# Turning the columns of layers 2, 3 and 4 by DMA instead of on TensorE, in a four-layer graph kernel

## The chip, the cores and the metric

One core of a Trainium2 chip runs the whole program. The metric is the device time of one execution in microseconds; the median of three runs of the kernel before is 1961.17 us (1961.09 to 1964.64). The engines are TensorE (PE, with PEld for its weight loads), VectorE (DVE), ScalarE (ACT), GpSimd (POOL) and SyncE (SP), which here issues all transfers.

## The reference

Sixteen graphs of 512 nodes with 256 features pass through four layers, each of the form x = x + layer(relu(layernorm(x))):

```python
h = jnp.maximum(_layernorm(x, axis=-1), 0.0)
x = x + _L0_gnn_ref(h, adj, ...)      # hypergraph convolution, twice
h = jnp.maximum(_layernorm(x, axis=-1), 0.0)
x = x + _L1_gnn_ref(h, ...)           # 8 heads: softmax(q k) + adj + exp(-adj), times v, times W_out
h = jnp.maximum(_layernorm(x, axis=-1), 0.0)
x = x + _L2_gnn_ref(h, adj, w, a)     # exp(leaky(tanh(s_i + s_j))) * adj, normed, times h w
h = jnp.maximum(_layernorm(x, axis=-1), 0.0)
x = x + _L3_gnn_ref(h, adj, W)        # relu([h, adj h / deg] W)
```

Each layer norm's output h (512 nodes in rows) is multiplied by weights, and for that TensorE needs it with the features on the partitions: its columns. They are what the change is about.

## The kernel before

A batch is one graph. Its 512 nodes lie as four row tiles of 128, its 256 features as two column tiles (FD = 2). Products in half precision are made from split values: a value is a f16 high half plus a f16 low half, and `split_product` (L1171) adds high x high, high x low and low x high.

The work of a batch is cut into three stages: F (layer 0, the layer norm of layer 1 and the first pair of q and k), A (attention of layer 1) and B (the output product of layer 1, layers 2 and 3). Part p runs F of batch p, A of batch p - 1 and B of batch p - 2 at once, so there are 18 parts, of which parts 2 to 15 are full. Within a part the work is a set of streams (`STREAMS`, L72), each a list of tasks that is in order; `ORDER` (L108) gives, for each engine, one letter per task, which says the stream whose next task follows. The order of each engine is thus written out by hand, each engine walks it (`walk`, L182), and semaphores tie the engines together. SyncE's list is in order too: a transfer that waits holds up all behind it.

PSUM has four banks that rotate among most products (`claim`, L1163: the use n waits until use n - 4 has been read), three for scores and one for the attention's output.

At the end of layer 0, the columns of h1 are made so: `h1` (L693, ScalarE) writes relu(layernorm) into `hrow` in f32 rows; `turned_rows` (L1252, TensorE) transposes it by f32 transposes into two banks (tasks h1t, four blocks each); `h1t` on ScalarE (L699) copies each bank times 256 into the high half of `cols` in f16; `low_columns` (L985, VectorE) makes the low half from the bank and the high half. `qk`, `v` and `zv` (L1262 to L1283) read `cols`. The same is done for h2 (`hb` into `cols3`, read by `y` and `sb`) and for h3 (`hb` into `cols3`, read by `zp`). The softmax rows of the attention are already turned in another way: ScalarE and VectorE or GpSimd make f16 halves in row form (`pieces`), and `turn` (L455, SyncE) turns each half by one DMA transpose of 128x1024 into `pt`, which `pv` (L1300) reads; `ht` (L446) and `oturn` (L471) turn the incidence matrix and the heads alike.

Tasks named below: score k (S9 is score 9) and pv k, k = 0 to 15, are a pair of heads and a row tile; wo, o2, z, m2, x1, zp, agg are products of four row tiles each; heads p scales the output of a pair; low k is a low half of the softmax rows.

Of the kernel before, what the change touches and what calls it, by code (L numbers as in the profile page):

```python
# [6 lines left out]
F16 = mybir.dt.float16  # L7
# [3 lines left out]
ALU = mybir.AluOpType  # L11
# [4 lines left out]
P = 128  # L16
# [41 lines left out]
def tiles(name, count, behind=None):  # L58

    tasks = []  # L60
    for t in range(count):
        tasks.append((name, t))
        if behind and t:
# [15 lines left out]
          + [("ln2",), ("h1",)] + tiles("h1t", FD)  # L79
# [19 lines left out]
    "B": ("B", tiles("wo", NT, "lnb2_stats") + [("lnb2",), ("h2",)]  # L99
          + tiles("h2t", FD) + tiles("y", NT) + [("sb",)] + tiles("leaky", NT) + tiles("pair_exp", NT)  # L100
          + tiles("o2", NT, "lnb3_stats") + [("lnb3",), ("h3",)] + tiles("h3t", FD) + tiles("zp", NT)
# [17 lines left out]
    "FAB": {
        "sp": ("JJJJXXTTFFFFTTTTTTTTTTTTTTOOBOO"),  # L120
        "pool": ("KWKKKFWGFBWWBBBWBFWBWWFOOFOO"),
        "act": ("VVEVEHVEEQEQJHQJEEEJHJEEHGHEFEQHEQZEQHFEFEFFBZZZFBBHEFEBEBHBBEBHBFBFEBFEBFEHEFHFFFFE"
                "EHFEEFFBFHBBEFEFEFFHEHBBBBFOFFOFOFO"),
        "dve": ("VMVMMVMMMVLQQMMQMMKFBKFBLFKBMMKBBBBBMLMBQMMFQQFFFFFFFFNMMLFBBMMFMBMBBBLFBBBMFFFBFFFF"
                "FBMBMNMBLBBBBBBMMMFFLFMFMBBNFFMFFLFFFFFFFFFBNBBFBBFBBBFF"),
        "pe": ("VVSVSVSQJQSQJSBKJKSJBKKBBPQSZQQSPFPPFSFFFZZZFBBSFBBSBBBPFSFFFPSBBPPBBPSFFPFFPSFFFFSB"
                "BPFFFFBPBFFFFBBPPBPFBBFBFF"),
    },
    "AB": {
        "sp": ("JJJJXXTTFFFFTTTTTTTTTTTTTTOOBOO"),  # L130
        "pool": ("KWKKKFWGFBWWBBBWBFWBWWFOOFOO"),
        "act": ("VVEVEHVEEQEQJHQJEEEJHJEEHGHEFEQHEQZEQHFEFEFFBZZZFBBHEFEBEBHBBEBHBFBFEBFEBFEHEFHFFFFE"
                "EHFEEFFBFHBBEFEFEFFHEHBBBBFOFFOFOFO"),
        "dve": ("VMVMMVMMMVLQQMMQMMKFBKFBLFKBMMKBBBBBMLMBQMMFQQFFFFFFFFNMMLFBBMMFMBMBBBLFBBBMFFFBFFFF"
                "FBMBMNMBLBBBBBBMMMFFLFMFMBBNFFMFFLFFFFFFFFFBNBBFBBFBBBFF"),
        "pe": ("VVSVSVSQJQSQJSBKJKSJBKKBBPQSZQQSPFPPFSFFFZZZFBBSFBBSBBBPFSFFFPSBBPPBBPSFFPFFPSFFFFSB"
                "BPFFFFBPBFFFFBBPPBPFBBFBFF"),
# [3 lines left out]
BANK_USES = {"dn", "m", "u", "w1", "gt", "z", "m2", "x1", "h1t", "qk", "v",  # L141
             "zv", "gz", "wo", "at", "sb", "h2t", "y", "o2", "h3t", "zp", "agg"}
# [46 lines left out]
def gnn_kernel(nc, x, adj, nodemask, W1, b1, gamma, beta, W2, b2, Wqkv, Wout, bout, w, a, W3, out):  # L189
    with ExitStack() as ctx:  # L190
# [3 lines left out]
        def sem(name):  # L194
# [37 lines left out]
        cols = sb("cols", [P, 2, FD, NODES], F16)  # L232
# [74 lines left out]
        by_act = {n: sem(f"{n}_act") for n in ("m", "u", "gt", "z", "m2", "h1t", "qk", "v",  # L307
                                              "zv", "at", "gexp", "sb", "h2t", "y", "h3t", "zp")}
        by_dve = {n: sem(f"{n}_dve") for n in ("dn", "m", "u", "h1t", "h3t", "w1", "z", "m2", "x1", "qk", "v", "max",
                                              "heads", "gz", "y", "h2t", "wo", "o2", "agg")}  # L310
# [13 lines left out]
        h1_done = sem("h1_done")  # L324
        xbias_done = sem("xbias_done")
# [64 lines left out]
        cols3 = hbt[:].rearrange("p f n -> p (f n)").bitcast(F16).rearrange("p (c f n) -> p c f n", c=2, f=FD)  # L390
# [5 lines left out]
        def _(sp):  # L396
# [57 lines left out]

            def turn(b, k):  # L455
# [40 lines left out]
            walk("sp", {("F", "load_adj"): load_adj, ("F", "load_x"): load_x, ("F", "ht"): ht, ("A", "turn"): turn, ("A", "orow"): oturn,  # L496
# [89 lines left out]
        def _(act):  # L586
# [830 lines left out]
```

## Time and profile before

| | |
|---|---|
| median of three runs | 1961.17 us |
| the profiled execution | 1959.52 us |
| its span, first to last instruction | 1957.8 us |
| TensorE busy | 1833.8 us, 94% of the span |
| ScalarE busy | 1474.6 us, 75% |
| VectorE busy | 1405.8 us, 72% |
| GpSimd busy | 788.7 us, 40% |
| DMA queue of the kernel | 215.49 MB, 59.0% of 16 engines' span |
| mean granted clock of TensorE | 0.976 of 2.4 GHz |

The busy shares are means over parts that differ: the first and the last two parts lack whole stages. Which engine bounds a stretch is read from the table by stretches and from the order of time in one part.

### The profile page before, as it was taken

What the parts mean: (1) busy time and instruction counts of PE and PEld (TensorE: products, weight loads), DVE (VectorE), ACT (ScalarE), POOL (GpSimd) and SP (SyncE); (2) the same over time, 40 slices, a digit from 0 to 9 for tenths busy, and PEclk for the clock granted to TensorE, in tenths of its full rate; (3) what the DMA queues carried; (4) which work ended last, traced back from release to release, by engine and by line L of the source; (5) the groups of instructions that cost most, each with busy time, mean ns of one, the idle gap of its engine ahead of it and who ended that gap; (6) DMA issues with size and microseconds to landing.
All of it is one profiled execution on the core that took longest, in us unless ns stands there. A gap on an engine that the chain in (4) does not pass through costs nothing.

```text
span 1957.8 us, 45907 instructions
## 1 busy us (share of the span) xinstructions
PE 1833.8 (94%) x16286; PEld 1257.3 (64%) x16286; DVE 1405.8 (72%) x3452; ACT 1474.6 (75%) x3001; POOL 788.7 (40%) x732
## 2 busy tenths in 40 slices
PE   3679999999999999999999999999999999999866
PEld 2436566676767666676766667676766667676554
DVE  3567776868687786868778686868778686876722
ACT  2467787879778787878869787987878787896822
POOL 1032443534354352535345353434435353534421
PEclk9779999999999999999999999999999999999988
DMA  5036756657575765657576665757566565655730
GB/s 138 30 60 110 150 95 126 112 105 141 98 151 95 142 107 126 111 93 161 95 147 99 130 105 103 148 98 147 95 144 104 116 125 90 156 96 107 119 74 11
DMA packets 706800, 218.41 MB, mean 112 GB/s; under 512 B 669456, under 2 KB 689552, under 8 KB 706576
## 3 DMA queue, kind: packets, MB, share of 16 engines
q1 hardware_dynamic: 706576, 215.49, 59.0%
q8 instruction: 133, 2.18, 0.4%
q14 instruction: 91, 0.75, 0.1%
HBM read 47.62 MB, written 8.39 MB: 29 GB/s over the span
## 4 chain that ended last, share of the span: by engine, by line
PE 69%; ACT 9%; issue 6%; DVE 5%; SPq 5%; DMA 4%; POOL 1%; ACTq 0%; DVEq 0%; POOLq 0%
PE bank L1175 19%; PE psS L1296 7%; PE psO L1314 7%; PE bank L1230 6%; PE bank L1376 5%; PE bank L1323 5%; PE bank L1332 4%; DMA pt<-pieces 3%; PE bank L1248 3%; PE bank L1361 2%; ACT rows L736 2%; SPq L467 2%; PE bank L1258 2%; PE bank L1239 1%; PE bank L1195 1%
## 5 line engine op out<-in xcount | busy, mean ns | idle before, releaser
L559 POOL TENSOR_TENSOR pieces<-rows,pieces 128x1024 f16<-128x1024 f32 x128 | 273.6, 2138 | 396.4 <-ACT pieces L749 396.4
L1006 DVE CUSTOM_DVE_ANT_0 rows<-psS,mbias,escale 128x512 f32<-128x512 f32 x512 | 371.6, 745 | 81.9 <-PE psS L1296 56.2
L736 ACT ACTIVATE rows<-rows,lowest 128x512 f32<-128x512 f32 x512 | 365.9, 719 | 67.0 <-DVE lowest L1006 66.8
L749 ACT ACTIVATE pieces<-rows 128x1024 f16<-128x1024 f32 x256 | 270.2, 1056 | 3.6 <-DMA pt<-pieces 2.1
L1314 PEld LDWEIGHTS psO<-vs,pt 128*128 128x128 f16 x6144 | 205.3, 98 | 51.9 <-DMA pt<-pieces 20.7
L1314 PE MATMUL psO<-vs,pt 128*128 128x64 f16 x6144 | 216.1, 194 | 16.9 <-DMA pt<-pieces 16.6
L1296 PE MATMUL psS<-qk 64*128 64x512 f16 x1536 | 212.4, 382 | 11.8 <-DVE lowest L1006 11.7
L1175 PE MATMUL bank<-cols,wqks 128*128 128x512 f16 x768 | 186.2, 387 | 3.0 <-DVE cols L991 3.0
L553 POOL TENSOR_TENSOR th<-th,adjb 128x512 f32<-128x512 f32 x64 | 82.1, 1283 | 202.5 <-ACT th L766 202.5
L1014 DVE TENSOR_TENSOR pieces<-rows,pieces 128x1024 f16<-128x1024 f32 x128 | 156.8, 1225 | 8.0 <-ACT pieces L749 8.0
L577 POOL TENSOR_TENSOR th<-th,adjb 128x512 f32<-128x512 f32 x64 | 85.7, 1351 | 144.6 <-ACT th L800 144.6
L1175 PEld LDWEIGHTS bank<-cols,wqks 128*128 128x128 f16 x768 | 72.4, 99 | 91.7 <-issue 21.7
L1296 PEld LDWEIGHTS psS<-qk 64*128 64x128 f16 x1536 | 54.6, 94 | 116.3 <-issue 76.6
L1361 PE MATMUL bank<-yz,th 128*128 128x257 f32 x512 | 121.9, 391 | 5.9 <-POOL th L577 5.9
L565 POOL TENSOR_TENSOR opiece<-orow,opiece 128x512 f16<-128x512 f32 x64 | 73.8, 1154 | 131.7 <-ACT opiece L758 131.7
L1376 PE MATMUL bank<-yz,adjb 128*128 128x256 f32 x512 | 119.6, 382 | 0.9 <-ACT hb L818 0.9
L976 DVE SCALAR_TENSOR_TENSOR qk<-bank,wback,qk 128x512 f16<-128x512 f32 x128 | 93.2, 746 | 36.7 <-ACT qk L709 36.6
L1323 PE MATMUL bank<-zs,th 128*128 128x256 f32 x512 | 118.9, 380 | 0.0
L1230 PE MATMUL bank<-w2t,rbuf 128*128 128x256 f32 x512 | 116.9, 387 | 0.9 <-ACT rbuf L680 0.9
L709 ACT ACTIVATE qk<-bank,wback 128x512 f16<-128x512 f32 x128 | 87.0, 680 | 38.4 <-PE bank L1175 37.1
L1083 DVE SCALAR_TENSOR_TENSOR bank<-bank,rdeg,hb 128x256 f32<-128x256 f32 x64 | 31.5, 493 | 114.1 <-PE bank L1376 114.1
L1361 PEld LDWEIGHTS bank<-yz,th 128*128 128x128 f32 x512 | 96.4, 193 | 26.2 <-POOL th L577 6.8
(178 smaller groups left out, 3997.3 us busy)
## 6 DMA issues: line engine op xcount, KB each, us to landing
rbuf<-in_adj_dram SPq DMA_DIRECT2D x16, 1024.0 KB, 6.1
adjb<-in_adj_dram SPq DMA_DIRECT2D x64, 256.0 KB, 3.6
xs<-in_x_dram SPq DMA_DIRECT2D x16, 512.0 KB, 8.2
pt<-pieces SPq DMA_TRANSPOSE x512, 3.3
out_dram<-hb SPq DMA_DIRECT2D x16, 512.0 KB, 3.0
mrow<-in_nodemask_dram SPq DMA_DIRECT2D x16, 64.0 KB, 7.9
th<-in_L_gnn_W_dram SPq DMA_DIRECT2D x2, 512.0 KB, 8.7
adjb<-in_L_gnn_W_qkv_dram SPq DMA_DIRECT2D x4, 256.0 KB, 5.1
```

The costliest lines, as they stand in the source:

```text
L559: pool.tensor_tensor(pieces[:, n % PIECE_SLOTS, 1], rows[:, n % ROW_SLOTS], pieces[:, n % PIECE_SLOTS, 0], ALU.subtract).then_inc(low_done ...
L736: act.activation(rows[:, slot, e, :], rows[:, slot, e, :], ACT.Exp, bias=lowest[:, slot, e:e + 1], scale=-1.0, accum_out=esum[:, p % 2, t, ...
L749: act.activation(pieces[:, n % PIECE_SLOTS, 0], rows[:, n % ROW_SLOTS], ACT.Copy).then_inc(high_done, 1)
L1006: dve.tensor_tensor_reduce(rows[:, slot, e, :], psS[b.nth(2 * PAIR_TILES, g) % 3][:], mbias[:, b.slot], escale[:, b.slot, k % NT:k % NT + ...
L1014: dve.tensor_tensor(pieces[:, n % PIECE_SLOTS, 1], rows[:, n % ROW_SLOTS], pieces[:, n % PIECE_SLOTS, 0], ALU.subtract).then_inc(low_done[ ...
L1175: last = pe.matmul(out_, stationary(i, f), moving(j, f), start=(n == 0), stop=(n == len(steps) - 1))
L1230: last = pe.matmul(out_[:, 0:D], rbuf[:, t, h * P:(h + 1) * P], w2t[:, h, :], start=(h == 0), stop=(h == HD - 1))
L1296: last = pe.matmul(psS[(first + e) % 3][:], qk16[half, 0, i, p, t * P:(t + 1) * P], qk16[half, 1, j, p, :], start=(n == 0), stop=(n == len ...
L1314: last = pe.matmul(to, pt[:, n % TURNED_SLOTS, i, e, j, :], vs[:, j, 2 * p + e, c, :], start=(m == 0), stop=(m == len(steps) - 1))
L1323: last = pe.matmul(out_[:, 0:D], th[:, t, j * P:(j + 1) * P], zs[:, j, :], start=(j == 0), stop=(j == NT - 1))
L1361: last = pe.matmul(out_[:, 0:D + 1], th[:, t, j * P:(j + 1) * P], yz[:, j, 0:D + 1], start=(j == 0), stop=(j == NT - 1))
L1376: last = pe.matmul(out_[:, 0:D], adjb[:, t, j * P:(j + 1) * P], yz[:, j, 0:D], start=(j == 0), stop=(j == NT - 1))
```

## The change

The three transposes on TensorE, with their six PSUM banks, six copies and six low halves per batch, go away. In their place `h1`, `h2` and `h3` on ScalarE end with one copy of all four row tiles times 256 into a f16 high half in row form; `low_columns` on VectorE makes the low half in row form from the f32 rows; and `columns` on SyncE turns each half (128x1024) by a DMA transpose. The column tiles get a new layout (row tile before feature tile), so that `qk` and `sb` read their moving operand in four runs of 128 columns, and the u columns are written in four runs. The halves lie in memory that is free at that time: `hpiece` in `mm`, `hbpiece` in the first two tiles of `th`; hence waits for the last readers (gz ahead of h2, o2 ahead of h3) and for the transfers (`at` and `m` of the next batch). The order of all five engines in a part is written anew.

```diff
-          + [("ln2",), ("h1",)] + tiles("h1t", FD)
+          + [("ln2",), ("h1",), ("h1_low",), ("h1t",)]
...
-        "sp": ("JJJJXXTTFFFFTTTTTTTTTTTTTTOOBOO"),
+        "sp": ("JJJXJXTFTFFTFTTTBTTTTTTTBTTTFOOBOO"),
...
-        cols = sb("cols", [P, 2, FD, NODES], F16)
+        cols = sb("cols", [P, 2, NT, FD, P], F16)
...
+        hpiece = mm[:].rearrange("p t c d -> p (t c d)").rearrange("p (c n) -> p c n", c=2)
+        hbpiece = th[:].rearrange("p t n -> p (t n)")[:, 0:2 * NODES].bitcast(F16).rearrange("p (c n) -> p c n", c=2)
...
+            def columns(high, low, to, source, turned_):
+
+                def turn_columns(b):
+                    if source is hpiece:
+                        sp.wait_ge(ready["w1"], b.nth(4, 4))
...
+                    elif turned_ is h3turned:
+                        sp.wait_ge(ready["y"], b.nth(4, 4))
...
+                        sp.wait_ge(ready["sb"], b.nth(1, 1))
...
+                    elif b.before().exists():
+                        sp.wait_ge(ready["zp"], b.before().nth(4, 4))
...
+                    sp.wait_ge(high, b.nth(1, 1))
+                    sp.sem_inc(sp_went, 1)
+                    sp.dma_start_transpose(to[:, 0].rearrange("p t f n -> p (t f) n"), source[:, 0]).then_inc(turned_, 16)
+                    sp.wait_ge(low, b.nth(1, 1))
+                    sp.sem_inc(sp_went, 1)
+                    sp.dma_start_transpose(to[:, 1].rearrange("p t f n -> p (t f) n"), source[:, 1]).then_inc(turned_, 16)
+                return turn_columns
...
@@ h1 on ScalarE; h2 and h3 likewise @@
-            def h1t(b, f):
-                act.wait_ge(ready["h1t"], b.nth(2, f + 1))
-                act.activation(cols[:, 0, f, :], bank_of(b, "h1t", f), ACT.Copy, scale=COL_SCALE)\
-                    .then_inc(by_act["h1t"], 1)
+                act.wait_ge(h1_done, b.nth(4, 4))
+                act.activation(hpiece[:, 0], hrow[:].rearrange("p t d -> p (t d)"), ACT.Copy, scale=COL_SCALE).then_inc(h1_high, 1)
...
             def h2(b):
                 act.wait_ge(ln_scale["lnb2"], b.nth(4, 4))
+                act.wait_ge(ready["gz"], b.nth(4, 4))
...
+            def low_columns(high, source, piece, done):
+
+                def low_half(b):
+                    dve.wait_ge(high, b.nth(1, 1))
+                    dve.scalar_tensor_tensor(piece[:, 1], source[:].rearrange("p t d -> p (t d)"), COL_SCALE, piece[:, 0],
+                                             ALU.mult, ALU.subtract).then_inc(done, 1)
+                return low_half
...
             def qk(b, p, c):
-                pe.wait_ge(by_dve["h1t"], b.nth(2, 2))
+                pe.wait_ge(h1turned, b.nth(32, 32))
...
-                              lambda part, f: cols[:, part, f, :])\
+                              lambda part, f: cols[:, part, :, f, :])\
```

The orders, as the letters spell them out around the three boundaries (tasks of one engine from left to right):

```
TensorE before: ... wo3 pv0 qk21 S6 zv0 qk30 qk31 S7 pv1 dn pv2 pv3 m0 S8 m1-3 zv1-3 u0 h2t S9 u1 y0 ...
TensorE after:  ... pv0 qk30 S6 qk31 gz3 wo3 pv1 dn zv0 S7 pv2 m0-3 pv3 zv1 S8 zv2 zv3 u0 S9 u1 pv4 S10 y0 ...
TensorE before: ... o23 pv8 S13 gt0 gt1 pv9 gt2 gt3 pv10 S14 z0-3 S15 h3t pv11 m20-23 zp0 ...
TensorE after:  ... o23 gt0-3 pv9 pv10 S14 z0-3 S15 pv11 m20-23 pv12 zp0 ...
TensorE before: ... x13 zp2 zp3 pv13 pv14 agg0 pv15 h1t0 agg1 agg2 h1t1 agg3 qk00 qk01
TensorE after:  ... x13 zp2 zp3 pv13 pv14 agg0 pv15 agg1 agg2 agg3 qk00 qk01
ScalarE after:  ... zv0 m0 high6 m1 m2 m3 h2 zv1-3 exp14 ... z0 exp26 exp27 z1 h3 z2 z3 ... zp0-3 h1 orow0 orow1 orow2 qk00 orow3 qk01
VectorE after:  ... heads0 m_low2 m_low3 max15 max16 max17 h2_low low6 ... z1 z2 z3 h3_low max30 ... ln2 agg0 heads3 h1_low agg1 ...
SyncE after:    adjb0-2 adj adjb3 x turn0 ht0 turn1 ht1 ht2 turn2 ht3 turn3-5 h2 turn6-12 h3 turn13-15 h1 orow0 orow1 store orow2 orow3
```

## Rows read from the trace of the kernel before

**Rows 1.** Table by stretches, parts 2 to 15; its heading names the columns:

```profile
core 0: us, PE busy (x) PEld busy (x) DVE busy (x) ACT busy (x) POOL busy (x), PEclk, DMA share, GB/s
205.66:1777.70 1572.04, 1564.69 (x14197) 1077.68 (x14198) 1206.45 (x2979) 1272.34 (x2604) 685.94 (x631) 1.00 0.64 119
```

**Rows 2.** Timeline of TensorE around h2: start, us, line, tiles, count:

```profile
910.51 0.86 PE L1314 MATMUL psO<-vs,pt 128*128 128x64 f16 x24
...
928.09 1.04 PE L1258 MATMUL bank<-ident,hb 128*128 128x128 f32 x8
929.06 0.82 PE L1296 MATMUL psS<-qk 64*128 64x512 f16 x6
929.82 1.90 PE L1206 MATMUL bank<-htm,mm 128*128 128x512 f16 x8
```

**Rows 3.** Timeline of TensorE from behind o2 to the first zp:

```profile
953.22 0.86 PE L1314 MATMUL psO<-vs,pt 128*128 128x64 f16 x24
...
958.42 0.87 PE L1314 MATMUL psO<-vs,pt 128*128 128x64 f16 x24 [0.96 <-DMA pt<-pieces]
...
959.98 7.17 PE L1230 MATMUL bank<-w2t,rbuf 128*128 128x256 f32 x32
...
967.86 1.09 PE L1258 MATMUL bank<-ident,hb 128*128 128x128 f32 x8
968.79 0.86 PE L1314 MATMUL psO<-vs,pt 128*128 128x64 f16 x24
969.49 0.27 PE L1239 MATMUL bank<-hz,hmat 128*128 128x256 f16 x1
...
973.04 1.46 PE L1175 MATMUL bank<-w3s,hbt 128*128 128x512 f16 x6
```

**Rows 4.** Timeline of TensorE from the last x1 to the first qk:

```profile
979.82 2.75 PE L1175 MATMUL bank<-w3s,hbt 128*128 128x512 f16 x12
...
986.33 0.64 PE L1258 MATMUL bank<-ident,hrow 128*128 128x128 f32 x4
986.80 3.63 PE L1376 MATMUL bank<-yz,adjb 128*128 128x256 f32 x16
990.26 0.60 PE L1258 MATMUL bank<-ident,hrow 128*128 128x128 f32 x4
990.70 1.90 PE L1376 MATMUL bank<-yz,adjb 128*128 128x256 f32 x8
992.43 2.75 PE L1175 MATMUL bank<-cols,wqks 128*128 128x512 f16 x12
```

**Rows 5.** Timeline of ScalarE: h2, h3 and h1 of the same part:

```profile
925.36 2.06 ACT L774 ACTIVATE hb<-xb,nmr,rstd 128x256 f32<-128x256 f32 x4
...
965.75 2.06 ACT L806 ACTIVATE hb<-xb,nmr,rstd 128x256 f32<-128x256 f32 x4
...
983.45 2.07 ACT L696 ACTIVATE hrow<-xs,nmr,rstd 128x256 f32<-128x256 f32 x4
```

**Rows 6.** Timeline of VectorE: low6 and heads3 of the same part:

```profile
928.07 1.22 DVE L1014 TENSOR_TENSOR pieces<-rows,pieces 128x1024 f16<-128x1024 f32 x1
...
986.60 0.69 DVE L1027 TENSOR_TENSOR orow<-psO,einv 128x512 f32<-128x512 f32 x1 [0.18 <-PE psO L1314]
```

**Rows 7.** Groups by form: count, busy us, mean ns, idle ahead:

```profile
L749 ACT ACTIVATE pieces<-rows 128x1024 f16<-128x1024 f32 x256 | 270.2, 1056 | 3.6 <-DMA pt<-pieces 2.1
...
L893 DVE SCALAR_TENSOR_TENSOR wvs<-xb,wscale,wvs 128x1024 f16<-128x1024 f32 x1 | 1.3, 1280 | 0.0
```

**Rows 8.** Instructions of line 467, the transposes from pieces to pt:

```profile
DMA to landing us min/median/max: 3.0/3.3/10.4
```

**Rows 9.** Timeline of TensorE in part 17: h3 and the product behind it:

```profile
1934.75 1.97 PE L1258 MATMUL bank<-ident,hb 128*128 128x128 f32 x8 [6.00 <-ACT hb L806]
1938.13 6.92 PE L1175 MATMUL bank<-w3s,hbt 128*128 128x512 f16 x24 [1.41 <-DVE hbt L991]
```

**Rows 10.** Timeline of TensorE in part 1, behind a long wait:

```profile
172.17 0.87 PE L1314 MATMUL psO<-vs,pt 128*128 128x64 f16 x24 [3.94 <-DMA pt<-pieces]
...
174.16 1.97 PE L1223 MATMUL bank<-ident,rbuf 128*128 128x128 f32 x8
```

More of the change, by code:

```diff
@@ L118 @@
     },
     "FAB": {
[L120 to L127, printed above, removed]
+        "sp": ("JJJXJXTFTFFTFTTTBTTTTTTTBTTTFOOBOO"),
@@ L305, in gnn_kernel @@
         ready = {n: sem(f"{n}_ready") for n in sorted(PRODUCTS)}
[L307 to L310, printed above, removed]
+        by_act = {n: sem(f"{n}_act") for n in ("m", "u", "gt", "z", "m2", "qk", "v",
+                                              "zv", "at", "gexp", "sb", "y", "zp")}
+        by_dve = {n: sem(f"{n}_dve") for n in ("dn", "m", "u", "w1", "z", "m2", "x1", "qk", "v", "max",
+                                              "heads", "gz", "y", "wo", "o2", "agg")}
         mask_done = sem("mask_done")
@@ L324, in gnn_kernel @@
         h1_done = sem("h1_done")
+        h1_high = sem("h1_high")
+        h1_low = sem("h1_low")
+        h1turned = sem("h1turned")
+        h2_high = sem("h2_high")
+        h2_low = sem("h2_low")
+        h2turned = sem("h2turned")
+        h3_high = sem("h3_high")
+        h3_low = sem("h3_low")
+        h3turned = sem("h3turned")
         xbias_done = sem("xbias_done")
@@ L494, in store @@
                 sp.dma_start(out[b.index].rearrange("(t p) d -> p t d", p=P), hb[:]).then_inc(out_stored, 16)
-            walk("sp", {("F", "load_adj"): load_adj, ("F", "load_x"): load_x, ("F", "ht"): ht, ("A", "turn"): turn, ("A", "orow"): oturn,
+            walk("sp", {("F", "load_adj"): load_adj, ("F", "load_x"): load_x, ("F", "ht"): ht, ("A", "turn"): turn,
+                           ("F", "h1t"): columns(h1_high, h1_low, cols[:], hpiece, h1turned),
+                           ("B", "h2t"): columns(h2_high, h2_low, cols3, hbpiece, h2turned),
+                           ("B", "h3t"): columns(h3_high, h3_low, cols3, hbpiece, h3turned), ("A", "orow"): oturn,
                            ("B", "load_adj"): load_adjb, ("B", "store"): store})
@@ L643, in m @@
                 act.wait_ge(binv_done, b.nth(8, 2 * t + 2))
+                if t == 0 and b.before().exists():
+                    act.wait_ge(h1turned, b.before().nth(32, 32))
                 act.activation(mm[:, t, 0, :], bank_of(b, "m", t)[:, 0:D], ACT.Copy,
@@ L783, in sb_ @@
                                    bias=sj8[:, j:j + 1], scale=wback[:, 6:7]).then_inc(by_act["sb"], 1)
-            def h2t(b, f):
-                act.wait_ge(ready["h2t"], b.nth(2, f + 1))
-                if f == 0 and b.before().exists():
-                    act.wait_ge(ready["zp"], b.before().nth(4, 4))
-                act.activation(cols3[:, 0, f, :], bank_of(b, "h2t", f), ACT.Copy, scale=COL_SCALE)\
-                    .then_inc(by_act["h2t"], 1)
             def y(b, t):
@@ L803, in h3 @@
                 act.wait_ge(ln_scale["lnb3"], b.nth(4, 4))
+                act.wait_ge(ready["o2"], b.nth(4, 4))
                 for t in range(NT):
@@ L1250, in x1 @@
                 last.then_inc(ready["x1"], 1)
-            def turned_rows(name, stage, done, source):
-                def rows(b, f):
-                    pe.wait_ge(done, b.nth(4, 4))
-                    out_ = claim(b, stage, name, f)
-                    for t in range(NT):
-                        last = pe.transpose(out_[:, t * P:(t + 1) * P], source[:, t, f * P:(f + 1) * P], ident[:])
-                    last.then_inc(ready[name], 1)
-                return rows
             def qk(b, p, c):
-                pe.wait_ge(by_dve["h1t"], b.nth(2, 2))
+                pe.wait_ge(h1turned, b.nth(32, 32))
                 if not b.before().exists():
```

125 lines of the change are left out of this document (68 added, 57 removed).

## The prediction, made before the run

> **What bounds the kernel now.** I read the stretch table first. From 205.66 to 1777.70 us fourteen full parts run, each with layers 0, 1 and 2/3 of three batches at once, and TensorE is busy for 1564.69 of 1572.04 us at full clock [rows 1]. So a part takes 112.29 us, of which TensorE stands idle for 0.53: nothing else bounds these parts, and a microsecond taken from TensorE's list is a microsecond of the time as long as nothing new makes it wait. DMA is busy for 0.64 of that stretch, ScalarE for 0.81, VectorE for 0.77. Outside the stretch (part 0, part 1, parts 16 and 17, 386 us together) whole stages are missing, and chains between engines set the end.
>
> Then the order of time on TensorE in one part, with the three layer boundaries [rows 2 to 4]. Each boundary has the same shape: the last product of a layer, a layer norm through VectorE, GpSimd and ScalarE, the transposes, the next product. TensorE fills the time with other streams' work, and the length of that fill (the cover) is what the change uses.
>
> **What is removed from TensorE.** The eight transposes of h2 stand from 928.09 to 929.06, 0.97 us [rows 2]; those of h3 from 967.86 to 968.79, 0.93 us [rows 3]; those of h1 in two fours, 0.47 and 0.44 us [rows 4]. Together 2.81 us a part, with their weight loads hidden beside. Fourteen parts: -39.3 us. This is the whole gain on offer where TensorE is the bound.
>
> A rule of the Trainium skill speaks against the change: VectorE: DVE Perf Modes, "The three transpose paths" and "Rules for kernel authors", gives 390 ns for a 128x128 transpose on TensorE and 1309 ns by DMA, and advises TensorE where PSUM will do as the target. By its figures eight blocks would be 3.1 us against 10.5 us (estimates from that page); the rows have 0.97 us on TensorE [rows 2] and 3.3 us to landing by DMA [rows 8], so the ratio is the page's and both are a third of it. With 10.5 us each half would land 7.2 us later than I reckon, at three boundaries and fourteen parts some 300 us more; the measured 3.3 decides.
>
> **What is added.** Six PSUM copies on ScalarE and six low halves on VectorE per part (128x512 each) give way to three copies and three low halves of 128x1024, from SBUF. The nearest rows: the copy of the softmax rows, same shape and types, 1056 ns, and the same three-operand form on 128x1024, 1280 ns [rows 7]. Busy time is thus about even on both engines, and both have a fifth of the part free; cost nothing there, bounds -0.1 to +0.1 us a part. The u columns are now written in four runs of 128 and the moving operands of qk and sb are read in four runs; no row shows a read of that kind on TensorE. The columns are as many, so I take 0; the upper end, twice the time, is a rival below.
>
> Six DMA transposes more per part, each the shape of a `pieces` transpose: 3.3 us to landing [rows 8]. SyncE's list already has 40; it takes the new ones in order, and each waits for the two halves: behind the h2 entry stands turn6, behind h3 turn13, behind h1 the four of the heads. turn6 and turn13 feed pv6 and pv13, each more than 7 us further down TensorE's list, so I cost this at 0, at most the 0.96 us that one pv wait has now [rows 3]. ScalarE's orow2, which waits for a heads transpose, now stands ahead of the first qk copy; score 0 is five products (about 5 us) behind it, which covers it.
>
> **The covers, boundary by boundary.** The cost that matters is lateness at the first product behind each boundary.
>
> h1: from the end of the last x1 (979.82) to the first qk (992.43) are 12.61 us, 11.70 without the two fours [rows 4]; the order between is the old one. Needed: ScalarE's h1 starts 3.63 us in and takes 2.07 [rows 5], the copy 1.06: 6.76. On VectorE heads3 stands ahead of the low half and ends at 986.60 + 0.69, 7.47 in [rows 6]. Low half 1.28: 8.75. Landing 3.3: 12.05. Late by 0.35 us.
>
> h2: from the end of wo3 (910.51) to the old transposes were 17.58 us [rows 2]. The new order puts pv0, three qk and one score ahead of wo3 (0.70 + 3 x 1.38 + 0.76 = 5.6 less) and S9, u1, pv4, S10 in (0.76 + 1.73 + 0.70 + 0.76 = 3.95 more; u1 is its 1.90 less the overlap of 0.17 that its neighbours have): 15.9 us to y0. h2 started at 925.36, 14.85 in [rows 5]; it still stands behind m3, which comes 5.6 + 1.46 us sooner (pv3 and S8 now follow it): 7.8. VectorE's low6 stood 2.71 us behind the start of h2 [rows 5, 6]; h2_low takes its place, with one more maximum (0.7) ahead: 11.2. Plus 1.28 and 3.3: 15.8. On time by 0.1.
>
> h3: from the end of o23 (953.22) to the old transposes 14.64 us [rows 3]. Out go pv8, S13 and the 0.96 us wait (2.42), in come pv11, four m2 (3.55) and pv12 (4.95): 17.2 us to zp0. h3 stood at 965.75, 12.53 in [rows 5]; less 2.42 and, since it now goes ahead of z2, less one z tile (7.11 / 4 = 1.78): 8.3. Plus 2.07 and 1.06: 11.5. z2 and z3 with their low halves come first on VectorE (an estimate, 1.2; between 0 and 1.78): 12.7. Plus 1.28 and 3.3: 17.2. On time to the tenth.
>
> So all three covers are used up to within some tenths. I take 0.65 us of new waiting a part (0.35 for h1, 0.3 for what the semaphores between six more hand-overs and the scatter of landings add), between 0 (landings at the fastest 3.0) and 4.2 (below). Fourteen parts: 9.1 us.
>
> **The ends.** Where nothing covers, as in part 17, the old way needed 3.38 us from the end of h3 to its first product [rows 9]; the new one needs 1.06 + 1.28 + 3.3 = 5.64, so 2.3 us more. It is paid once in part 0 (h1), about once in part 1 (h1), twice in part 17: +9.2 us. Part 16 has h2 and h3 as well, among a whole batch's attention that can cover them; 0, between -4 (two times the transposes at half clock) and +4.6 us (two ends).
>
> Sum: -39.3 + 9.1 + 9.2 = -21.0 us. The profiled execution took 1959.52 us (span 1957.8), which gives 1938.5; the median of the runs is 1.65 us above it, so 1940.
>
> **Rivals.** *The covers are too short, and it gets slower.* The place is the three first products of each part: if the low half lands only 3.3 us after the high one, instead of 3.3 after its own issue, h1 is late by 6.8 + 6.6 - 11.7 = 1.7 us, h2 by 1.6, h3 by 0.9: 4.2 a part, against 2.81 saved. Fourteen parts +19, four ends at +4.3 each +17: 1998. It decides from 2.15 us of lateness a part, where the ends are no longer paid for. Waits of some 4 us would cost more: after one of 3.94 us eight transposes took 1.97 us, against 1.04 at full clock, that is 1.2 for 2.4 GHz [rows 2, 10]. For it: the covers have no slack at all. By the rule of the Trainium skill above (VectorE: DVE Perf Modes) this is the case to expect. Against it: 36 transposes of 3.3 us one after another would be 119 us in a part of 112, so they do overlap. Chance 0.18.
>
> *The gain is eaten by the queue.* SyncE's list stands still at the new entries until the halves are ready, the pt transposes behind them come late, and the waits of pv, at most the idle 0.5 us a part now, grow by about 1.5 us on top of my 0.65: the sum returns to 0, 1961. For it: the largest single idle in the rows of a full part is a pv that waits for pt [rows 3]. Against it: the new entries stand where the halves of the following turn are late as well. Chance 0.14.
>
> *All covers hold and the new orders help parts 1 and 16.* No lateness, ends as reckoned or better: -39.3 + 9.2 and up to 6 off, 1925 to 1931. Chance 0.15.
>
> *It doesn't do what it says:* reads in four runs slow the moving operand. Twice the time of 54 products a part would be some 12 us a part, 2130. Nothing in the rows points to it. Chance 0.03.
>
> **How the numbers follow.** Forecast (1932 to 1955) 0.50, full gain 0.15, eaten 0.14, slower by short covers 0.18, slow reads 0.03. Two in ten outside: range 1925 to 1970, from the case without lateness to the first half of the short covers. A measurement of this kernel tells about 0.2% (4 us) from no change. Faster by more than that 0.66, within it 0.14, slower 0.20.
>
> **What would show it.** Right: the period of the full parts falls from 112.3 to about 110.1 us; no TensorE row with the identity and hb or hrow; waits of under 0.5 us at qk, y0 and zp0, put down to the new DMA; new transposes landing in 3.0 to 3.5 us. Part 17 is 4 to 5 us longer. Wrong: waits of over 2 us at any of the three, a clock under 1.00 in the full parts, pv waits of more than 2 us a part, or qk products that take longer than now (2.75 us for twelve [rows 4]).

## The result, and the profile after

The kernel after takes 1956.03 us in the median of 20 runs (1952.57 to 1961.35), the kernel before on the same chip 1961.99 us. The ratio is 0.9964 with an interval of 0.9956 to 0.9972: faster, inside the range, but by 6 us where 21 were forecast. The profiled execution took 1956.11 us, its span is 1954.1. The profiled execution of the kernel before was 2.5 us under its median, so that the two profiled spans differ by 3.7 us only.

Table by stretches of the kernel after (parts 2 to 15, part 0, part 1, part 16, part 17), columns as in [rows 1]:

```profile
211.75:1764.13 1552.38, 1535.01 (x13860) 1041.26 (x13861) 1197.93 (x2938) 1279.09 (x2562) 697.42 (x631) 1.00 0.75 134
0.00:111.59 111.59, 48.64 (x262) 33.93 (x262) 47.49 (x108) 38.52 (x70) 17.56 (x29) 0.89 0.27 66
111.59:211.75 100.16, 80.17 (x776) 49.27 (x777) 67.15 (x156) 71.68 (x143) 33.52 (x27) 0.87 0.66 113
1764.13:1864.20 100.07, 85.74 (x790) 54.52 (x790) 63.74 (x146) 70.48 (x138) 36.85 (x29) 0.95 0.65 123
1864.20:1954.10 89.90, 45.94 (x215) 33.09 (x214) 21.77 (x57) 22.26 (x40) 16.24 (x18) 0.76 0.18 45
```

The fourteen full parts went from 1572.04 us [rows 1] to 1552.38, that is -1.40 us a part where -2.16 was forecast (-2.81 + 0.65). TensorE's busy time fell by 1564.69 - 1535.01 = 29.7 us, 2.12 a part, and its idle time rose from 0.53 to 1.24 us a part. The other parts together rose from 385.8 to 401.7 us, where +9.2 was forecast: part 0 +3.7, part 1 +2.4, part 16 +5.0, part 17 +4.9. In the kernel before they were, in this order:

```profile
0.00:107.85 107.85, 50.15 (x271) 35.42 (x271) 46.48 (x109) 38.74 (x71) 17.47 (x29) 0.88 0.30 78
107.85:205.66 97.81, 82.93 (x785) 50.44 (x785) 67.18 (x157) 71.41 (x144) 30.16 (x26) 0.89 0.53 93
1777.70:1872.80 95.10, 85.47 (x807) 56.60 (x805) 63.57 (x149) 69.52 (x140) 38.84 (x30) 0.96 0.67 117
1872.80:1957.80 85.00, 50.56 (x230) 37.15 (x230) 22.07 (x59) 22.62 (x42) 16.26 (x18) 0.78 0.12 35
```

Waits of TensorE in the full parts (us in all, times, the longest), first the largest of the kernel before, then those after:

```profile
PE psO L1314 <- DMA pt<-pieces: 5.9, 9, 1.3
```

```profile
PE bank L1211 <- DMA hbt<-th: 12.0, 13, 1.5
PE bank L1211 <- DMA cols<-mm: 6.5, 5, 5.3
PE psS L1322 <- ACT qk L745: 2.0, 2, 1.0
PE psO L1340 <- DMA pt<-pieces: 1.1, 3, 0.6
```

The new transfers (`hbt<-th` for h2 and h3, `cols<-mm` for h1; 5.3 us of the latter belong to the end of part 1) are what it waits for now; the waits of pv for pt have shrunk from 5.9 us to 1.1. The chain of h3 in the part of [rows 3, 5], timeline of TensorE, ScalarE, VectorE and SyncE's queue:

```profile
949.92 1.91 PE L1259 MATMUL bank<-ident,rbuf 128*128 128x128 f32 x16
...
957.95 2.06 ACT L840 ACTIVATE hb<-xb,nmr,rstd 128x256 f32<-128x256 f32 x4
960.04 1.06 ACT L843 ACTIVATE th<-hb 128x1024 f16<-128x1024 f32 x1
...
962.08 1.21 DVE L1027 SCALAR_TENSOR_TENSOR th<-hb,th 128x1024 f16<-128x1024 f32 x1
...
963.38 1.24 SPq L485 DMA_TRANSPOSE hbt<-th  x1
...
968.11 1.47 PE L1211 MATMUL bank<-w3s,hbt 128*128 128x512 f16 x6 [1.23 <-DMA hbt<-th]
```

o23 ends at 949.92. h3 starts 8.0 us later (8.3 forecast), the low half 12.2 (12.7), and the last product ahead of zp ends at 966.88, 17.0 us behind o23 (a cover of 17.2 was forecast). This landing took 4.7 us from the issue, so zp waits for 1.23. The landings of all high and all low halves, least, median, most:

```profile
DMA to landing us min/median/max: 3.0/3.2/5.1
...
DMA to landing us min/median/max: 3.1/3.4/5.0
```

The median transfer lands as one to pt does [rows 8]. What makes the longer waits at zp is the scatter: of the fourteen full parts, the low half of h3 landed 4.3 to 5.0 us after its issue in five, and there zp came 1.0 to 1.7 us late; in the other nine it landed after 3.3 to 3.4 us, and zp was late by less than 0.1. (Late, here and below: further behind the start of the product ahead of it than in the run, described below, that turns the columns on TensorE, where these products are not kept waiting.) What makes some landings longer, the runs do not show. At the ends (timeline of TensorE in part 0, part 16 twice, part 17 twice):

```profile
111.59 4.59 PE L1211 MATMUL bank<-cols,wqks 128*128 128x512 f16 x12 [12.27 <-DMA cols<-mm]
...
1823.80 2.00 PE L1387 MATMUL bank<-yz,th 128*128 128x257 f32 x8 [3.68 <-POOL th L613]
...
1844.62 0.86 PE L1340 MATMUL psO<-vs,pt 128*128 128x64 f16 x24 [3.65 <-DVE orow L1063]
...
1901.02 4.22 PE L1211 MATMUL bank<-wy,hbt 128*128 128x257 f16 x24 [11.29 <-DMA hbt<-th]
...
1933.88 7.40 PE L1211 MATMUL bank<-w3s,hbt 128*128 128x512 f16 x24 [11.69 <-DMA hbt<-th]
```

For h3 in part 17 the old way needed 6.00 + 3.38 = 9.38 us [rows 9]; the new one needs 11.69, 2.31 more, as the prediction had it. Part 16's two waits of 3.7 us are for GpSimd and VectorE, and no transfer of the change is in them. In the second, though, VectorE's heads stand behind the new low half of h3 (1841.74 to 1842.97); in the run below that turns the columns on TensorE the same wait is 2.47 us.

Two things were to be settled. Where did 0.76 us a part of the gain go: to the new orders on TensorE (theory 1) or to slower products beside more transfers (theory 2)? And why do the ends cost 16 us and not 9?

### The profile page after: what moved, and what is told of

The parts are those of the page before. It is cut to its first block, busy times and chain, and to the rows that moved or that the text cites. A ratio compares the mean times of both kernels' runs of the same rounds, so it can differ in the third digit from the quotient of the medians.

```text
span 1954.1 us, 45219 instructions
## 1 busy us (share of the span) xinstructions
PE 1795.5 (92%) x15902; PEld 1212.1 (62%) x15902; DVE 1398.1 (72%) x3404; ACT 1482.0 (76%) x2953; POOL 801.6 (41%) x732
## 4 chain that ended last, share of the span: by engine, by line
PE 66%; ACT 8%; DMA 8%; POOL 5%; issue 5%; SPq 4%; DVE 4%; ACTq 0%; DVEq 0%; POOLq 0%
PE bank L1211 24%; PE psS L1322 7%; PE psO L1340 7%; PE bank L1387 5%; PE bank L1266 4%; PE bank L1349 4%; DMA hbt<-th 3%; PE bank L1284 3%; PE bank L1358 2%; DMA cols<-mm 2%; PE bank L1402 2%; DMA pt<-pieces 2%; PE bank L1259 1%; ACT rows L772 1%; PE bank L1242 1%
## 5 line engine op out<-in xcount | busy, mean ns | idle before, releaser
L595 POOL TENSOR_TENSOR pieces<-rows,pieces 128x1024 f16<-128x1024 f32 x128 | 280.3, 2190 | 453.0 <-ACT pieces L785 453.0
L1211 PE MATMUL bank<-cols,wqks 128*128 128x512 f16 x768 | 190.2, 389 | 19.8 <-DMA cols<-mm 18.7
L1387 PE MATMUL bank<-yz,th 128*128 128x257 f32 x512 | 129.2, 396 | 9.6 <-POOL th L613 9.6
L794 ACT ACTIVATE opiece<-orow 128x512 f16<-128x512 f32 x64 | 38.5, 625 | 98.4 <-DMA ot<-opiece 83.2
L1211 PE MATMUL bank<-w3s,hbt 128*128 128x512 f16 x384 | 95.1, 395 | 19.5 <-DMA hbt<-th 19.5
```

The costliest lines, as they stand in the source:

```text
L595: pool.tensor_tensor(pieces[:, n % PIECE_SLOTS, 1], rows[:, n % ROW_SLOTS], pieces[:, n % PIECE_SLOTS, 0], ALU.subtract).then_inc(low_done ...
L1211: last = pe.matmul(out_, stationary(i, f), moving(j, f), start=(n == 0), stop=(n == len(steps) - 1))
L1387: last = pe.matmul(out_[:, 0:D + 1], th[:, t, j * P:(j + 1) * P], yz[:, j, 0:D + 1], start=(j == 0), stop=(j == NT - 1))
```

## The experiments

Orders are spelled out as tasks where a diff shows them; S is a score. The kernel before was timed again beside each run, with medians of 1961.88 to 1965.23 us; a ratio compares with these, so ratios are safer to compare than times.

**The new orders, with the columns turned on TensorE.**

```diff
-                sp.dma_start_transpose(to[:, 0]..., source[:, 0]).then_inc(turned_, 16)
+                        last = pe.transpose(out_[:, t * P:(t + 1) * P], source[:, t, f * P:(f + 1) * P], ident[:])
...
 TensorE: ... zv(3) h2t(0) h2t(1) u(0) S9 u(1) pv4 S10 y(0) ...   S15 h3t(0) h3t(1) pv11 m2(0-3) pv12 zp(0) ...
```

> The new orders of all engines, with the columns still turned on TensorE (h2t behind zv3, h3t behind score 15, h1t around agg1 and agg2, as in the orders before). Theory 1 (the new orders themselves cost TensorE some 0.7 us of busy time a full part, because products are mixed more finely, o2 above all): a full part of 113.0 us against 112.3 before, no waits at the first qk, y0 and zp0, the time some 10 us above the kernel before, about 1972. Theory 2 (the extra transfers slow TensorE's products and the other transposes): without the transfers the orders cost nothing, a full part of 112.3 us, 1962.

1984.7 us, ratio 1.0095 (1.0078 to 1.0112): slower than either theory had it. Its full parts, from the table by stretches, and TensorE's first wait in them:

```profile
204.78:1794.23 1589.45, 1570.91 (x14197) 1078.12 (x14198) 1203.05 (x2979) 1280.36 (x2604) 686.51 (x631) 1.00 0.65 118
...
PE psS L1287 <- ACT qk L700: 16.0, 13, 2.5
```

TensorE does the same work as before and is busy for 1570.91 us, 6.2 more: 0.44 us a part is the order's, with no new transfer in the run. Most of the rest are the 16.0 us of waiting. In the new order ScalarE's orow(3) stands ahead of the second copy of qk, for which the first score waits, and orow(3) itself waits for a transfer of the heads (ScalarE, end of part 5; that copy follows at 664.59):

```profile
664.05 0.63 ACT L749 ACTIVATE opiece<-orow 128x512 f16<-128x512 f32 x1 [3.26 <-DMA ot<-opiece]
```

With the columns' transfers that wait is 2.0 us. Which products take the 0.44 is seen in the groups by form. First the kernel before, then this run, then after (whole run, busy us and mean ns):

```profile
L1361 PE MATMUL bank<-yz,th 128*128 128x257 f32 x512 | 121.9, 391 | 5.9 <-POOL th L577 5.9
...
L1175 PE MATMUL bank<-wvo,cols 128*128 128x256 f16 x384 | 47.9, 275 | 0.0
L1223 PE MATMUL bank<-ident,rbuf 128*128 128x128 f32 x256 | 37.0, 292 | 11.1 <-ACT rbuf L674 11.1
```

```profile
L1352 PE MATMUL bank<-yz,th 128*128 128x257 f32 x512 | 130.2, 398 | 9.6 <-POOL th L568 9.6
...
L1166 PE MATMUL bank<-wvo,cols 128*128 128x256 f16 x384 | 49.9, 273 | 0.0
...
L1214 PE MATMUL bank<-ident,rbuf 128*128 128x128 f32 x256 | 32.4, 282 | 11.1 <-ACT rbuf L665 11.1
```

```profile
L1387 PE MATMUL bank<-yz,th 128*128 128x257 f32 x512 | 129.2, 396 | 9.6 <-POOL th L613 9.6
...
L1211 PE MATMUL bank<-wvo,cols 128*128 128x256 f16 x384 | 49.9, 273 | 0.0
```

o2 (`yz,th`) costs 8.3 us more, zv 2.0 more, the f32 transposes of gt 4.6 less. A group's time counts the overlap of its last product with the next one at every cut, so it overstates somewhat. With each product counted only until the next one starts, in the full parts alone, o2 went from 100.1 to 105.7 us, zv from 36.8 to 39.6, gt from 27.8 to 24.4; all else together rose by 1.2 us. The new order cuts o2 by S12, pv7, pv8 and S13; in the kernel before it ran in two stretches, cut by pv6 and pv7.

**The transfers, with the old orders.**

```diff
 SyncE:  - ... turn6 turn7 ... turn12 turn13 ... turn15 orow(0) ...
         + ... turn6 h2t turn7 ... turn12 h3t turn13 ... turn15 h1t orow(0) ...
 VectorE, ScalarE, TensorE: the old lists; h2_low, h3_low, h1_low where the row products' low halves stood
```

> Columns turned by transfers, but all five orders as in the kernel before, with the low halves and the transfers set where the row products' steps stood. Theory 1 (the new chain is some 7 to 9 us longer than the one on TensorE and is covered only because the orders were changed): TensorE waits at qk, y and zp for some 3 to 6 us a part together, which is more than the 2.8 us of row products saved, and the run takes 1965 to 2010 us. Rival (the orders' new mixing costs 0.7 us a part and brings nothing, because other work covers the chain anyway): 1938 to 1945 us.

2138.0 us, ratio 1.0891 (1.0874 to 1.0907): theory 1 has the sign, and the loss is far above what it gave. Full parts and waits:

```profile
210.63:1936.05 1725.42, 1586.57 (x13861) 1058.71 (x13861) 1223.63 (x2938) 1287.63 (x2562) 699.88 (x631) 0.96 0.65 121
...
PE bank L1202 <- DMA hbt<-th: 114.8, 28, 5.4
```

8.2 us a part of waiting at y and zp, and the mean granted clock falls to 0.96 in this stretch. TensorE is busy for 51.6 us more than after with the same products, 38 of it in y and zp, which come right behind the waits. o2 takes 122.3 us here and zv 47.9, as before: their cost goes with the order and not with the transfers. So transfers alone lose 175 us, orders alone 20, and only both together gain.

**Six idle transfers in the kernel before.** Each part from 3 to 16 turns `wvs` six times more into a spare tile, at the places of the new transfers; each waits for the landing of the one before.

```diff
+                    sp.dma_start_transpose(spare[:], wvs[:, half].rearrange("p f n -> p (f n)")).then_inc(spare_in, 16)
...
 SyncE: ... turn5 + extra turn6 ... turn12 + extra turn13 turn14 turn15 + extra orow(0) ...
```

> The kernel before with six more DMA transposes of 128x1024 a part, at the places in SyncE's list where the changed kernel has them, from a constant into a spare tile that nobody reads (parts 3 to 16). Theory 1 (the transfers as such cost nothing): 1962, full parts 112.3 us, TensorE's products as long as before. Theory 2: o2 and agg get longer and pv waits for its transposes, some 0.7 us or more a part, about 1972.

1971.0 us, ratio 1.0034 (1.0021 to 1.0047), near what theory 2 expected, but TensorE's products show hardly any of it:

```profile
209.65:1785.32 1575.67, 1566.59 (x14197) 1078.47 (x14198) 1206.57 (x2979) 1272.98 (x2604) 686.93 (x631) 1.00 0.72 131
```

With a DMA share of 0.72 in place of 0.64 TensorE is busy for 1566.59 us against 1564.69, 0.14 us a part. The products are hardly slowed by transfers. What the run loses lies in waits and ends (in the profiled execution, the slowest of the twelve, the ends are 16.8 us longer than before). SyncE is held up here for each first landing, which the change does not do, so I take the 0.14 as the price of six transfers to TensorE's products, and no more can be read from this run.

**No wait for the low half.** Both transfers turn the high half, so what the low half adds to the products is left out.

```diff
-                    sp.wait_ge(low, b.nth(1, 1))
-                    sp.dma_start_transpose(to[:, 1]..., source[:, 1]).then_inc(turned_, 16)
+                    sp.dma_start_transpose(to[:, 1]..., source[:, 0]).then_inc(turned_, 16)
```

> The changed kernel, but both transfers of a boundary turn the high half, so the second leaves right behind the first and waits for no low half (the low halves are still computed, but are not used, so the columns' second parts are wrong); zp on ScalarE waits for the low half of h3 instead. Theory 1 (the waits at the first products come from the length of the chain high half, low half, landing): the second half lands about 1.1 us sooner, the idle time of TensorE falls from 1.24 to some 0.6 us a full part (-9 us) and each of four ends is 1.1 us shorter: about 1943. Theory 2 (they come from the load on the DMA queues, by which landings are late): the load is the same, so the waits stay, 1956.

1948.19 us, ratio 0.9913 (0.9897 to 0.993): 7.8 us under the kernel after by the medians, 10 by the ratios. Full parts:

```profile
215.95:1753.74 1537.79, 1530.76 (x13860) 1041.18 (x13861) 1198.50 (x2937) 1278.34 (x2562) 697.25 (x631) 1.00 0.75 136
```

The low half's transfer now leaves 1.28 us behind the high one's, where after it left 1.80 us behind (h1, median), 1.35 (h2) and 2.19 (h3). With these chains shorter by 0.52, 0.07 and 0.91 us the idle time is back at 0.50 us a part, and the DMA share is that of after. The waits go where the chain got shorter: the first qk is late by 0.05 us on average in place of 0.32, zp by 0.06 in place of 0.54, y by 0.35 in place of 0.44. Landings of 4.2 to 4.7 us still come at h3, and the slack now takes most of them. So the waits come from chains without slack.

4.3 us of busy time went too, 2.0 of it in agg: its last product is counted busy for 0.22 us when qk follows in time, and for its whole 0.38 when qk is late. The ends of the profiled execution are 9.0 us longer than after; why, it does not show.

**o2 in two pairs.**

```diff
- o2(0) S12 pv7 o2(1) pv8 o2(2) S13 o2(3)
+ o2(0) o2(1) S12 pv7 pv8 o2(2) o2(3) S13
```

> The changed kernel with one change in TensorE's order: the four o2 products stand in two pairs again (o20 o21 S12 pv7 pv8 o22 o23 S13), as in the orders before, where the new order parts them by scores and pv. Theory 1: an o2 costs 1.87 us instead of 1.79 on average when something else follows each, so -0.3 to -0.4 us a part, and S13 behind o23 lengthens the cover of h3 by 0.76 us, so part of zp0's waits goes too: 1947 to 1950. Theory 2: the order does not matter, 1956.

1974.69 us, ratio 1.0046 (1.0029 to 1.0064): missed. One wait is new:

```profile
PE psO L1337 <- DVE orow L1060: 13.3, 14, 1.0
```

pv8 now stands right behind pv7, and VectorE's heads(1) has to clear the output bank between them; in the kernel after, o2(1) fills that time. So one of o2's cuts is paid for by a wait that it saves.

**o2 grouped with the bank in mind.**

```diff
- o2(0) S12 pv7 o2(1) pv8 o2(2) S13 o2(3)
+ S12 pv7 o2(0) o2(1) pv8 o2(2) o2(3) S13
```

> The changed kernel with TensorE's eight entries around o2 in the order S12 pv7 o2(0) o2(1) pv8 o2(2) o2(3) S13, so that o2 is cut once and not by every score and pv, with one S and two o2 left between pv7 and pv8 for the heads to clear the output bank. Theory 1 (what TensorE lost is in its products, which run longer where f32 products of o2 alternate with other kinds; o2 went from 7.15 to 7.52 us a part): o2 comes back to about 7.25, with no new wait of pv8 on VectorE, and the run takes some 1950 to 1953 us. Theory 2 (the products run longer because the new transfers take the memory, not because of the order): o2 stays at 7.5 and the run at 1956.

1956.64 us, ratio 0.9966 (0.9952 to 0.9981). o2 is back at 122.1 us by its group, no wait of pv is new, and TensorE's busy time in the full parts is 1532.27 us, 0.2 us a part less than after. But the time of the run is that of after: 3 us is no more than the intervals can tell, and the ends of the profiled run were longer. The cause of o2's growth is shown; a gain from its cure is not.

**More cover at y and zp.**

```diff
- ... S10 y(0) ...  pv5 pv6 ...   pv12 zp(0) x1(0) zp(1) ...
+ ... S10 pv5 y(0) ...  pv6 ...   pv12 x1(0) zp(0) zp(1) ...
```

> The changed kernel with two entries of TensorE's order moved in a full part: pv5 goes ahead of the first y, and the first x1 ahead of the first zp, so that each of the two chains has some 0.7 and 1.8 us more work in front of it. Theory 1 (the 0.40 us before y and the 0.46 us before zp a part are covers that are short by 0 to 1.6 us): both waits go to about 0, the part takes 110.1 us instead of 110.9 and the run some 1944 to 1948 us. Rival (what is moved forward waits itself, for ScalarE's row products of m2 or for the transfer of pt, or the next thing behind becomes late): the waits change their place and the run stays at 1954 to 1958 us.

1956.63 us, ratio 0.9968 (0.9954 to 0.9981): the rival. TensorE's waits in the full parts:

```profile
PE bank L1208 <- DMA cols<-mm: 7.4, 5, 5.3
PE bank L1281 <- DVE mm L993: 5.4, 14, 0.4
...
PE bank L1208 <- DMA hbt<-th: 0.9, 3, 0.6
```

The 12.0 us at y and zp are down to 0.9, and a wait of x1 for the low halves of m2 on VectorE has come up in every part: x1(0), moved ahead of zp(0), now stands 0.4 us too early itself. The stretch takes 1551.67 us, as after, since TensorE's busy time has also grown, from 1535.01 to 1538.06 us.

**The old orders in parts 16 and 17 alone, with transfers.**

```diff
-    "AB": new orders
+    "AB": old orders, with h2t, h2_low, h3t, h3_low set in as above
```

> The changed kernel with the orders of the kernel before in the last two parts (16 and 17) alone, the low halves and the transfers set where the row products' steps stood. Theory 1 (part 16 lost 5 us because the new orders were made for a part that has a front stage in it, and part 16 has none): part 16 gets back some 3 to 5 us, part 17 is as after, 1951 to 1953 us. Rival (part 16 loses the time through the longer chains themselves, which nothing covers without a front stage): no gain, 1956 us or up to 5 us more.

1965.97 us, ratio 1.001 (0.9998 to 1.0022): the rival, and beyond the 1961 us that it allowed. In part 16:

```profile
1820.94 2.76 PE L1208 MATMUL bank<-wy,hbt 128*128 128x257 f16 x12 [8.14 <-DMA hbt<-th]
...
1859.70 1.89 PE L1208 MATMUL bank<-w3s,hbt 128*128 128x512 f16 x4 [6.29 <-DMA hbt<-th]
```

So old order with transfers is worse there by 7 us than new order with transfers; yet the new order alone had lost 4.1 us in part 16 (99.2 us in the first run above, against 95.1). These are single executions: part 16 with the lists of the kernel after took 100.1, 102.3 and 102.5 us in three runs.

**Three columns of 48 back on TensorE:** h1 of the first batch, h2 and h3 of the last.

```diff
+        def on_pe(name, b):
+            return b.index == (0 if name == "h1" else BATCHES - 1)
...
+                        last = pe.transpose(psS[f][:, t * P:(t + 1) * P], source[:, t, f * P:(f + 1) * P], ident[:])
```

> The changed kernel with three column turns of 48 put back on TensorE: h1 of the first batch, h2 and h3 of the last batch, where nothing else is to do while a transfer runs. ScalarE and VectorE copy from two score banks that are idle there. Theory 1 (at these three places the chain of copy, low half and transfer lies bare, 2.3 us each by the prediction; part 0 and part 17 lost 3.7 and 4.9 us): 1947 to 1950 us. Rival (the ends lose the time by the new order of the work or by a slow clock, not by the chain): 1955 to 1957 us.

1950.66 us, ratio 0.9937 (0.9923 to 0.9951). At part 0:

```profile
103.19 1.97 PE L1328 MATMUL psS<-ident,hrow 128*128 128x128 f32 x8 [5.60 <-ACT hrow L751]
106.57 4.79 PE L1246 MATMUL bank<-cols,wqks 128*128 128x512 f16 x12 [1.41 <-DVE cols L1057]
```

From the end of x1 (97.59) to the first qk are 8.98 us, where the kernel after has 12.27; the rest of the difference between 106.57 and 111.59 lies ahead of x1's end. In part 17 the two waits of 11.29 and 11.69 us became 5.70 + 3.35 and 6.00 + 3.38, but the products ahead of them ran at a lower clock (mean granted clock up to the last wo 0.76 against 0.80) and took some of it back.

**All ends as before the change:** the old orders in parts 16 and 17 with the last two batches turned on TensorE, and h1 of the first two batches on TensorE.

```diff
+BY_PE = {"h1p": (0, 1), "h2p": (14, 15), "h3p": (14, 15)}
...
-    "AB": new orders
+    "AB": old orders
```

> The changed kernel with its ends as before the change: parts 16 and 17 keep the orders of the kernel before and turn h2 and h3 of the last two batches on TensorE, and h1 of the first two batches is turned on TensorE too. Parts 2 to 15 are those of the changed kernel. Theory 1 (parts 0, 1, 16 and 17 lost 3.7, 2.4, 5.0 and 4.9 us to bare chains and to orders made for a full part): all of the 16 us come back, 1940 to 1943 us. Rival (part of it is the clock at the start and the end, or the old orders of part 16 cost as much with the new part 15 ahead of them, as the run with old orders and transfers did): 1946 to 1950 us.

1937.0 us, ratio 0.9877 (0.9855 to 0.9899), 19 us under the kernel after and better than theory 1 had it. The full parts, with the tasks of the kernel after:

```profile
206.20:1752.36 1546.16, 1534.24 (x13861) 1041.23 (x13861) 1198.08 (x2938) 1278.45 (x2563) 700.05 (x633) 1.00 0.73 135
```

All else takes 1934.2 - 1546.2 = 388.0 us, 2.3 more than before the change. 6 us of the difference to after lie in full parts that have the same lists, and so in the scatter between runs (these lists took 1546.2 to 1554.1 us in five runs); the ends gave 13.7. This version beats both kernels.

**These ends, the grouped o2 and the longer covers together.**

> The ends of the run before, the longer covers, and o2 cut once instead of by every score and pv, all together. Theory 1 (the three losses are separate: the ends 16 us, the waits at y and zp 0.8 us a part, o2's mixing 0.25 us a part): 1956 - 16 - 11 - 3 = about 1926 to 1932 us. Rival (they overlap, since what one of them frees the next late chain takes): 1936 to 1945 us.

```diff
+ BY_PE and "AB" as above; S12 pv7 o2(0) o2(1) pv8 o2(2) o2(3) S13; pv5 y(0); x1(0) zp(0)
```

1937.34 us, ratio 0.9875 (0.9854 to 0.9896): the same as the ends alone. The full parts take 1551.52 us, no less than after. The covers and o2 give nothing here, as in the two runs above; x1's wait for m2 is back with its 5.4 us.

**GpSimd's add behind the low half, in part 0.** In the kernel after (timelines of GpSimd and VectorE):

```profile
104.94 2.35 POOL L607 TENSOR_TENSOR xs<-xs,boutrow 128x1024 f32<-128x1024 f32 x1 [2.18 <-ACT hrow L735]
...
105.98 2.38 DVE L1027 SCALAR_TENSOR_TENSOR mm<-hrow,mm 128x1024 f16<-128x1024 f32 x1 [5.16 <-ACT mm L738]
```

```diff
                 pool.wait_ge(h1_done, b.nth(4, 4))
+                if b.index == 0:
+                    pool.wait_ge(h1_low, 1)
                 pool.tensor_tensor(xs[:, b.index % 3], ...
```

> The changed kernel with one wait more: in part 0 GpSimd's add of boutrow to xs (two operands from SBUF, 2.35 us) begins only when VectorE has finished the low half of h1. In the changed kernel it began 1.04 us before that low half, which took 2.38 us there and 1.21 in nearly all other parts. Theory 1 (the low half, which now reads two operands from SBUF where the old one read PSUM, cannot run while GpSimd's add does): the low half of part 0 takes 1.2 us, the wait at the first qk falls from 12.27 to about 11.1 us, and the run gains about 1.2 us, which its time alone can hardly show: 1954 to 1957 us. Rival (the first low half is slow because it is the first, or because of something else in part 0): it takes 2.4 us again and the wait stays at 12.3.

1955.53 us, ratio 0.9963 (0.9949 to 0.9977), and in part 0:

```profile
103.31 1.23 DVE L1029 SCALAR_TENSOR_TENSOR mm<-hrow,mm 128x1024 f16<-128x1024 f32 x1 [5.16 <-ACT mm L740]
...
104.68 2.34 POOL L609 TENSOR_TENSOR xs<-xs,boutrow 128x1024 f32<-128x1024 f32 x1 [4.60 <-DVE mm L1029]
...
107.89 5.30 PE L1213 MATMUL bank<-cols,wqks 128*128 128x512 f16 x12 [11.24 <-DMA cols<-mm]
```

The low half takes 1.23 us and the wait 11.24: theory 1, 1.03 us of the 12.27. The Trainium skill (SBUF — State Buffer, "SBUF: two separate sides") says that a VectorE operation with two operands from SBUF and a GpSimd operation that reads SBUF exclude each other, and whichever starts first holds the way for its whole length. The rows agree: the add ended at 107.29, and the low half, 1.2 us long elsewhere, 1.07 us later at 108.36. The old low halves, half as large, read one operand from PSUM and took 0.69 us each in part 0, the first of them beside the same add.

## Why the prediction was right and wrong

*The bound and the transposes on offer: right.* TensorE is busy for 98.9% of the full parts after, and no row with the identity and hb or hrow is left in them.

*The step that failed first: TensorE's list was taken as the old one without its transposes.* "Orders new" was read for the covers and not costed for TensorE itself. The orders cost 0.44 us of busy time a part (the first run), 6.2 us in all, mostly in o2 and zv.

*The second: the covers, right for h1, too short for h2 and h3.* In the part read, h1's first qk comes 12.08 us behind x1 (974.21 to 986.29; forecast 12.05), and h3's chain is no longer than forecast up to its low half, as shown above:

```profile
974.21 2.75 PE L1211 MATMUL bank<-w3s,hbt 128*128 128x512 f16 x12
...
980.71 5.44 PE L1402 MATMUL bank<-yz,adjb 128*128 128x256 f32 x24
986.29 2.76 PE L1211 MATMUL bank<-cols,wqks 128*128 128x512 f16 x12
```

Over all fourteen parts the first qk is late by 0.32 us on average (0.35 forecast), y by 0.44 and zp by 0.54 (both forecast on time, with 0.3 set aside for everything else). Together that is 1.30 us a part where 0.65 was reckoned, 18.1 us and not 9.1. The forecast took the median landing for every landing; with no slack left, each longer one is a wait. The choice of 3.3 us by the row [rows 8], against the Trainium skill's DMA figure (VectorE: DVE Perf Modes, "The three transpose paths"), was borne out by 3.2 and 3.4 in the median.

Idle time rose by only 0.71 us a part, and that this lies near the 0.65 is luck. The waits of pv for pt shrank by 4.8 us in all, where the prediction saw no change, and some of the lateness is counted as busy time: the last agg product's 0.16 us alone (0.38 less 0.22) in every part. That is the greater part of the 0.25 us by which TensorE's busy time fell less than the transposes' 2.81 (from the first run to after it fell by 2.56).

*The third: part 16 at zero.* It cost 5.0, just beyond the upper bound of 4.6. The new order alone lost 4.1 there in the one execution with TensorE's transposes, so the bound's two bare chains are hardly its main cause. That the order was made for a part with a stage F, which fills the time of GpSimd and of the heads, is argued and not shown: the old order with transfers was worse still, and the old order with the old transposes, at 97.0 us in the run with all ends as before, was not back at 95.1 either.

*The fourth: part 0 at 2.3.* It cost 3.7, but 0.4 of that lies ahead of x1's end. From there to the first qk it took 8.97 us before (98.88 to 107.85) and 12.27 after, 3.30 more: the forecast, and 1.03 for the add on GpSimd. Parts 1 and 17 came as forecast, 2.4 and 4.9 against 2.3 and 4.6; for part 17 that is luck, since it took 92.1 to 92.5 us, and not 89.9, in four other runs with the same list of TensorE. The Trainium skill (VectorE: DVE Perf Modes, "Rules for kernel authors") advises TensorE for a 128x128 transpose where PSUM will do as the target. At these bare places the runs agree: with the columns on TensorE part 0 needs 8.98 us for 12.27.

The terms: -21.0 forecast, + 6.2 (the order), + 9.0 (late first products), - 4.8 (waits of pv), + 5.0 + 1.4 + 0.3 (parts 16, 0, 17) = -3.9; the spans differ by -3.7. Smaller waits and overlaps are left out, and the parts scatter by some us between runs, so that the sum comes this close is partly luck.

*The rivals.* Short covers came in part with these orders (1.30 us a part, where it would get slower from 2.15); with the old orders they came in full, and the clock made them dearer, as the rival had it. The gain eaten by SyncE's queue gave 1961, close in time and wrong in its mechanism: the waits of pv fell. Reads in four runs cost nothing that shows: twelve qk products take 2.76 us in the run with the old orders, 2.75 before [rows 4].

## What to carry to other kernels

Where one engine is busy for 99% of a stretch, cost a new order on that engine as work: count how often each f32 product is cut by products of another kind, and try the order with the old way of doing things to see its price. Cost the first and last parts by themselves; a list made for the full part can lose there what it wins, and here keeping the old way in the four end parts was worth more than twice the whole change (13.7 us against 6). A cover that fits the median landing is too short: leave slack for the long ones. Moving work ahead of a late chain's product helps only as far as what is moved is not late itself.

## What the runs showed of the hardware beyond what was expected

Cutting o2's f32 products by f16 ones in four stretches in place of two lengthened their group from 121.9 to 129.2 us, with or without the new transfers (130.2 without); two stretches again brought it back to 122.1. A VectorE operation that took one operand from PSUM was undisturbed by GpSimd (0.69 us beside an add and behind it); with both operands in SBUF it took 2.38 us in place of 1.21 beside a GpSimd add. DMA transposes of the same shape landed 3.0 to 5.1 us after their issue. In the run where TensorE waited 8.2 us a part at y and zp, the mean granted clock of the stretch was 0.96 and not 1.00, and the same products were busy 3.7 us a part (51.6 / 14) longer.
